# First graph: x's low parts, odd H casts, column counts and u's banks assigned anew

**Profile.** How to read it: one execution, slowest core, us unless ns; L and a number is a source line. 1 busy time by engine, 2 the same in 40 slices (tenths; PEclk the granted TensorE clock), 3 DMA queues, 4 the chain that set the end, 5 groups by cost and what they waited for, 6 DMA issues and landing times.

```text
span 729.7 us, 10151 instructions
## 1 busy us (share of the span) xinstructions
PE 709.1 (97%) x2969; PEld 545.0 (75%) x2969; DVE 520.2 (71%) x1257; ACT 331.0 (45%) x654; POOL 276.2 (38%) x335
## 2 busy tenths in 40 slices
PE   5899999999999999999999999999999999999995
PEld 4674888768886788858888588875888668885784
DVE  6839777786777966778767777778677796674625
ACT  4415276153652447343572627616375244734332
POOL 4520554115530364404533054421563035440444
PEclk9999999999999999999999999999999999999998
DMA  8617700576017540286203970067502651011001
GB/s 279 218 58 204 200 2 7 164 177 173 1 58 194 122 144 0 57 230 139 91 0 106 211 199 2 0 167 178 172 0 58 180 136 29 0 30 57 2 0 57
DMA packets 88563, 74.87 MB, mean 103 GB/s; under 512 B 69208, under 2 KB 69856, under 8 KB 88544
## 3 DMA queue, kind: packets, MB, share of 16 engines
q1 hardware_dynamic: 88544, 74.64, 37.3%
HBM read 51.52 MB, written 8.42 MB: 82 GB/s over the span
## 4 chain that ended last, share of the span: by engine, by line
PE 96%; DMA 2%; DVE 1%; issue 1%; POOL 0%; ACT 0%; POOLq 0%; DVEq 0%; SPq 0%; ACTq 0%
PE bank L869 16%; PE bank L880 16%; PE bank L785 16%; PE bank L860 15%; PE bank L840 15%; PE bank L778 14%; PE bank L750 2%; PE bank L848 1%; DMA adj_sb<-in_adj 1%; DMA dinv_row<-degrees 1%; PE bank L739 1%; DVE junk L462 1%; DVE H L444 0%; PE bank L797 0%; DMA degrees<-dinvT 0%
## 5 line engine op out<-in xcount | busy, mean ns | idle before, releaser
L785 PE MATMUL bank<-HT,mid 128*128 128x512 f32 x512 | 119.8, 394 | 2.2 <-DVE whole L509 2.2
L869 PE MATMUL bank<-feat,H 128*128 128x512 f32 x512 | 119.0, 392 | 0.0
L880 PE MATMUL bank<-mid,HT 128*128 128x512 f32 x512 | 117.4, 389 | 0.0
L785 PEld LDWEIGHTS bank<-HT,mid 128*128 128x128 f32 x512 | 97.0, 190 | 23.4 <-issue 3.0
L860 PE MATMUL bank<-w,hidT 128*128 128x257 f32 x512 | 113.9, 379 | 0.0
L840 PE MATMUL bank<-vT,w 128*128 128x512 f32 x256 | 111.3, 592 | 1.9 <-DVE vT L560 1.9
L880 PEld LDWEIGHTS bank<-mid,HT 128*128 128x128 f32 x512 | 96.1, 188 | 19.9
L869 PEld LDWEIGHTS bank<-feat,H 128*128 128x128 f32 x512 | 96.1, 188 | 19.9
L860 PEld LDWEIGHTS bank<-w,hidT 128*128 128x128 f32 x512 | 96.9, 189 | 14.9
L778 PE MATMUL bank<-feat,H 128*128 128x512 f32 x448 | 102.7, 389 | 0.0
L314 ACT ACTIVATE hidT<-bank,b1col 128x512 f32<-128x512 f32 x64 | 43.9, 685 | 126.9 <-PE bank L840 126.9
(11 more groups left out here) (80 smaller groups left out, 802.0 us busy)
## 6 DMA issues: line engine op xcount, KB each, us to landing
adj_sb<-in_adj SPq DMA_DIRECT2D x64, 512.0 KB, 5.1
x_sb<-in_x SPq DMA_DIRECT2D x32, 256.0 KB, 3.3
out<-resid SPq DMA_DIRECT2D x32, 256.0 KB, 2.8
w_row<-in_adj SPq DMA_DIRECT2D x8, 512.0 KB, 5.9
dinv_row<-degrees SPq DMA_DIRECT2D x8, 512.0 KB, 4.8
HT<-H SPq DMA_TRANSPOSE x56, 4.7
w<-in_w2t SPq DMA_DIRECT2D x1, 512.0 KB, 6.3
w<-in_w1t SPq DMA_DIRECT2D x1, 512.0 KB, 6.4
```

The costliest lines, as they stand in the source:

```text
L785: mm = nc.tensor.matmul(banks[g][:, :], mid[:, k, part * D + b * P:part * D + (b + 1) * P], HT[:, k, h * BANK:(h + 1) * BANK], start=(k == ...
L869: mm = nc.tensor.matmul(banks[P_BANK[j]][:, :], H[:, k, j * P:(j + 1) * P], feat[:, k, :], start=(k == 0), stop=(k == K - 1))
L880: mm = nc.tensor.matmul(banks[S_BANK[j]][:, :], HT[:, k, j * P:(j + 1) * P], mid[:, k, :], start=(k == 0), stop=(k == K - 1))
```

**Old kernel.**

| | before |
|---|---|
| runs, us | 730.87, 729.49, 730.51; median 730.51 |
| profiled execution, us | 731.59 |
| its span, us | 729.7 |
| PE busy | 709.1 us, 97% |
| DVE busy | 520.2 us, 71% |
| ACT busy | 331.0 us, 45% |
| POOL busy | 276.2 us, 38% |
| chain that ended last, by engine | PE 96%, DMA 2%, DVE 1%, issue 1% |
| mean granted TensorE clock | 0.994 |

**Computes.**

```python
def hypergraph_conv(x, adj, W, b):
    H = (adj != 0).astype(x.dtype)
    w = adj.reshape(N, -1)[:, :C]                       # first row of adj
    xw = jnp.einsum('ncd,hd->nch', x, W)
    Dn = jnp.einsum('nce,ne->nc', H, w)                 # 1 / Dn where > 0
    Be = H.sum(axis=1)                                  # 1 / Be where > 0
    m = Be[:, :, None] * jnp.einsum('nce,nch->neh', H, xw)
    return Dn[:, :, None] * jnp.einsum('nce,neh->nch', H, m) + b

h = layer_norm(jax.nn.relu(hypergraph_conv(x, adj, W1, b1)), gamma, beta)
x = _layernorm(x + hypergraph_conv(h, adj, W2, b2) + x)
```

**Change tried.** In the first graph, GpSimd no longer makes x's low parts and the odd blocks of H: VectorE makes the low parts after each even block, and ScalarE casts the odd blocks. VectorE no longer adds pairs of H16 blocks for the counts; TensorE counts from all eight blocks, in 64 matmuls instead of 40, ahead of u's last block instead of behind it. u's tile j goes to bank j instead of `U_BANK[j]` (2, 3, 0, 1, 4, 5, 6, 7), and the waits of v's sums for their banks follow it. The later graphs are untouched.

```diff
@@ VectorE, first graph @@
                 set_h16(0, k)
                 if k % 2 == 0:
                     even_h(0, k)
-                if k in (1, 3, 5):
-                    dve.wait_ge(h16_set, k + 1)
-                    nc.vector.tensor_tensor(pair_total[:, k // 2, :], H16[:, k - 1, :], H16[:, k, :],
-                                            ALU.add).then_inc(total_set, 1)
+                if k % 2 == 0:
+                    x_low(0, k // 2)
...
-                    combine(j, u_scaled, u_whole, banks[U_BANK[j]])
+                    combine(j, u_scaled, u_whole, banks[j if first else U_BANK[j]])
@@ ScalarE, first graph @@
             x_high(0, 0)
-            x_high(0, 1)
             for i in range(PAIRS):
                 store_turned(2 * i)
-                if 1 <= i < PAIRS - 1:
+                odd_h(0, 2 * i + 1)
+                if i + 1 < PAIRS:
                     x_high(0, i + 1)
                 store_turned(2 * i + 1)
@@ GpSimd @@
-            first_x_low(0)
-            first_x_low(1)
-            first_odd_h(1)
-            first_odd_h(3)
-            first_x_low(2)
-            first_odd_h(5)
-            first_x_low(3)
-            first_odd_h(7)
@@ TensorE, first graph @@
                         if k + 1 < K:
                             turn(k + 1)
+                        else:
+                            pe.wait_ge(turn_set, K - 1)
+                            for j in range(K):
+                                for i in range(K):
+                                    mm = nc.tensor.matmul(banks[TURN_BANK[0]][:, j:j + 1],
+                                                          H16[:, i, j * P:(j + 1) * P], ones16[:],
+                                                          start=(i == 0), stop=(i == K - 1))
+                            mm.then_inc(total_done, 1)
                         pe.wait_ge(x_lo, k // 2 + 1)
                         pe.wait_ge((h_even, h_odd)[k % 2], k // 2 + 1)
                         for j in range(LATE):
-                            mm = nc.tensor.matmul(banks[U_BANK[j]][:, :], H[:, k, j * P:(j + 1) * P],
+                            mm = nc.tensor.matmul(banks[j][:, :], H[:, k, j * P:(j + 1) * P],
                                                   feat[:, k, :], start=(k == 0), stop=(k == K - 1))
...
-                    pe.wait_ge(total_set, PAIRS - 1)
-                    pe.wait_ge(turn_set, K - 1)
-                    summands = [pair_total[:, i, :] for i in range(PAIRS - 1)] + [H16[:, K - 2, :], H16[:, K - 1, :]]
-                    for j in range(K):
-                        for i, summand in enumerate(summands):
-                            mm = nc.tensor.matmul(banks[TURN_BANK[0]][:, j:j + 1], summand[:, j * P:(j + 1) * P],
-                                                  ones16[:], start=(i == 0), stop=(i == len(summands) - 1))
-                    mm.then_inc(total_done, 1)
...
                         if k < G:
-                            pe.wait_ge(u_whole, U_BANK.index(k) + 1)
+                            pe.wait_ge(u_whole, k + 1)
```

More of the change, by code:

```diff
@@ L118, in graph_kernel @@
         banks = [ctx.enter_context(nc.psum_tensor(f"bank{i}", [P, BANK], F32)) for i in range(8)]
-        pair_total = HT16[:, 0:PAIRS - 1, :]
         turned = [banks[b][:, :].bitcast(BF16).rearrange("p (j c) -> p j c", c=P) for b in TURN_BANK]
@@ L132, in graph_kernel @@
         ident16_set, ones16_set = sem("ident16_set"), sem("ones16_set")
-        turn_done, turn_set, total_set, total_done = (sem("turn_done"), sem("turn_set"), sem("total_set"),
-                                                      sem("total_done"))
+        turn_done, turn_set, total_done = sem("turn_done"), sem("turn_set"), sem("total_done")
         dinvT_done, dinvT_set = sem("dinvT_done"), sem("dinvT_set")
@@ L285, in scale_u_lo @@
                         act.wait_ge(s_resid, n * K)
-                    nc.scalar.activation(scaled_lo[:, j % 2, :], banks[U_BANK[j]][:, D:2 * D], ACT.Copy,
+                    nc.scalar.activation(scaled_lo[:, j % 2, :], banks[j if first else U_BANK[j]][:, D:2 * D], ACT.Copy,
                                          scale=binv[:, j:j + 1]).then_inc(u_scaled, 1)
@@ L753, in graph @@
                                 mm.then_inc(u_done, 1)
-                    pe.wait_ge(total_set, PAIRS - 1)
-                    pe.wait_ge(turn_set, K - 1)
-                    summands = [pair_total[:, i, :] for i in range(PAIRS - 1)] + [H16[:, K - 2, :], H16[:, K - 1, :]]
-                    for j in range(K):
-                        for i, summand in enumerate(summands):
-                            mm = nc.tensor.matmul(banks[TURN_BANK[0]][:, j:j + 1], summand[:, j * P:(j + 1) * P],
-                                                  ones16[:], start=(i == 0), stop=(i == len(summands) - 1))
-                    mm.then_inc(total_done, 1)
                     pe.wait_ge(turn_set, K)
                     for j in range(LATE, K):
-                        if U_BANK[j] == TURN_BANK[0]:
+                        if j == TURN_BANK[0]:
                             pe.wait_ge(count_set, K)
                         for k in range(K):
-                            mm = nc.tensor.matmul(banks[U_BANK[j]][:, :], H[:, k, j * P:(j + 1) * P],
+                            mm = nc.tensor.matmul(banks[j][:, :], H[:, k, j * P:(j + 1) * P],
                                                   feat[:, k, :], start=(k == 0), stop=(k == K - 1))
@@ L794, in graph @@
                             pe.wait_ge(beta_set, HB)
-                            pe.wait_ge(u_whole, U_BANK.index(6) + 1)
+                            pe.wait_ge(u_whole, 6 + 1)
                             for b in range(HB):
@@ L801, in graph @@
                             pe.wait_ge(dinv_set, 1)
-                            pe.wait_ge(u_whole, U_BANK.index(7) + 1)
+                            pe.wait_ge(u_whole, 7 + 1)
                             nc.tensor.transpose(banks[7][0:K, 0:P], dinv[:], ident[:]).then_inc(dinvT_done, 1)
```

**Outcome.** The kernel needs nearly the same time, 0.45% less.

The changed kernel took 727.01 us (median of six runs, 726.28 to 727.65) against 730.69 us before (six runs, 729.49 to 731.21). The ratio is 0.9955, with a 95% interval of 0.9942 to 0.9969: faster by 3.7 us by the medians, by 3.3 us by the ratio, and by 2.3 to 4.2 us by its interval.

The account below looks back on a forecast made before the run. TensorE was taken to bound the program (97% busy). Counts +0.6, waits -2.2 and clock -1.7 summed to -3.3 us, about 727.2 us, range 726.0 to 728.9.

Parts of the forecast that it names:

- TensorE bounds the stretch, and what is saved there passes through to the end: Whole program: TensorE 97% busy; first-graph savings pass on through the dinv transpose, the degrees round trip and z.
- Moving x's low parts and the odd H casts off GpSimd brings nothing: Start of first graph: first H16 compare falls from 1.38 to 0.69 us, paying for x's low part; no gain.
- 24 more count matmuls cost 0.6 us and yet bring the first tile earlier: Before u's last block: 64 count matmuls take 1.6 us, not 1.01; first combined tile some 0.8 us earlier.
- u's own banks and the earlier tiles return 2.2 us of waits: Start of v: TensorE's waits of 1.28 and 0.96 us vanish, as tiles arrive ahead of use; 2.2 us returned.
- Without the gaps the clock doesn't fall, worth 1.7 us: After v's waits: matmuls take 230 ns instead of 276 as the granted clock stays up; 1.7 us saved.
- The way to the other side: Ramp: ScalarE's casts cost TensorE about 2 us, clock falls ahead of z for 1.7; about 731 us; slower 0.04.

**Why the prediction was right.**

The cause, outright: the kernel got 3.7 us faster, by the medians, because TensorE no longer stands still where v begins in the first graph. Two waits of 1.28 and 0.96 us are gone from the trace, and so is the fall of its clock behind them, by which v's first 40 matmuls had taken 11.19 us instead of 9.33. The changed kernel pays 0.58 us of that for 24 more count matmuls. Forecast were 727.2 us (3.3 us less, as +0.6 for the counts, -2.2 for the waits, -1.7 for the clock); measured were 727.01.

- *TensorE bounds the stretch, and what is saved there passes through to the end: right.* In the two traces z starts 4.21 us earlier and the span is 4.3 us shorter.
- *Moving x's low parts and the odd H casts off GpSimd brings nothing: right.* Moved alone, they gave a ratio of 1.0000 (0.9991 to 1.0009). With GpSimd's work given back to it, the changed kernel had 0.9943 (0.9926 to 0.9960), no worse than the 0.9955 of the change as it is. The first H16 compare did go from 1.38 to 0.69 us, and the low part of x used the time, as forecast.
- *24 more count matmuls cost 0.6 us and yet bring the first tile earlier: right.* They cost 0.58 us. The first combined tile starts at 28.14 us instead of 28.70, 0.56 us earlier; 0.8 was forecast, and u ran 0.3 us later up to the counts. With the counts put back behind u's last block a wait of 0.94 us returned.
- *u's own banks and the earlier tiles return 2.2 us of waits: right, and it takes both.* With the old banks put back one wait of 0.98 us returned; with own banks alone in the kernel before, 0.94 us was left.
- *Without the gaps the clock doesn't fall, worth 1.7 us: the mechanism is right, but the size is not a fixed one.* When useless matmuls filled the two waits in the kernel before, its next 38 matmuls took 8.87 us instead of 10.49 while v's start did not move, and none of 12 runs had the low mean clock that goes with the fall. But the forecast took one profiled execution for all. In a later set of runs, on one chip, only 10 of 30 runs of the kernel before had that low clock (0.994 or 0.995), with a median of 730.88 us; 18 runs with 0.996 or 0.997 had a median of 729.30 us. Where the fall rarely occurs the change is worth about 1.6 us less.
- *Not foreseen:* in the two traces the second block of u took 0.41 us longer, and the round trip of the inverse degrees 0.88 us less. The load at its end took from 3.41 to 4.37 us over the eight traced kernels: 3.73 with useless matmuls in the two waits, 3.41 with x's low parts and the odd H casts alone moved, 3.47 in the changed kernel with GpSimd's work given back. So no part of the change is shown to set it, and what does stays open.
- *Luck in the number:* the forecast lies 0.2 us from the median, its terms less near to the traces (-3.3 against -4.21 us). The traced execution of the kernel before had the fall and the longest of these loads, and took 731.59 us, 0.9 us above its median. Four of the six runs of the kernel before took 730.51 us or more, near the later runs with the low clock (730.66 us and more); their own clocks are not known. On the chip where 10 of 30 runs had the low clock, the median before was 729.67 us; there the gain should have been smaller than the forecast, which counts the fall in full, but the changed kernel was not measured there.
- *The way to the other side did not come.* It was that ScalarE's casts hold TensorE up in u, for some 2 us, and that the clock falls at the wait ahead of z. TensorE ran through u without a gap, and behind the wait of 1.0 us ahead of z the clock stayed at 1.00.

The clock in rows: before, TensorE stood still for 1.28 us, worked for two matmuls, stood still for 0.96 us, and the window from 35 to 40 us then shows a granted clock of 0.69, a mix of the full 2.4 GHz and the lower 1.2: from 36 to 38 us it was 0.50. After, it did not stand still there and the window shows 1.00. The Trainium skill, page "TensorE: Matmul & The Clock Gate", section "What's actually happening", says that the clock has these two levels and that activity decides between them. The trace agrees (0.50 behind the waits, 1.00 with useless matmuls in them). The Trainium skill says in that section, too, that the number of slow matmuls at a kernel's start varies from run to run of the same kernel; no run here shows that, since each kernel was traced once.

VectorE in rows: H16's first compare took 1.38 us beside GpSimd's subtraction, and 0.69 us with GpSimd idle. The Trainium skill, page "SBUF — State Buffer", section "SBUF: two separate sides", says that VectorE and GpSimd share a pair of SBUF ports, which for some VectorE operations one of the two engines holds at a time. The trace agrees as far as these two durations go. TensorE got little of it: VectorE spent the time on x's low part, and the second block's transposes started at 9.26 us instead of 9.37.

**What to carry to other kernels.**

A wait of TensorE between two stages can have two prices: its length, and, in some executions, matmuls at half the clock behind it. Both are read from the rows behind the wait, but the second should be weighed by how often it occurs, which the mean clock of the single runs tells. Two short waits in a row may need two repairs (here earlier counts and other banks), and each alone leaves one wait standing. Freeing GpSimd, which nothing on the chain waited for, was worth nothing measurable here, although it made one operation of its neighbour VectorE twice as fast.

**What the runs showed of the hardware beyond what was expected.**

- By the mean clock of its runs, the same kernel on the same chip had the fall behind 2.24 us of waits in some executions (10 of 30) and not in others; with 1.6 us at stake, this one switch parts most of the runs of the kernel before into those near 729.3 and those near 730.9 us.
- A wait's length alone does not decide it: in the trace of the kernel before, the clock fell behind waits of 1.28 and 0.96 us with two matmuls between them, and stayed at 1.00 behind the single wait of 1.9 us ahead of z (to 64 us at least).
- The granted clock does not show the slow start: in the ramp the first six 128x512 matmuls of u took 2.67 us (445 ns each) in every trace where they are on the chain, and later sixes 1.44 us (240 ns), while the windows view shows 1.00 from the start. How soon the faster pace came differed: u's second block took 1.44 us in the kernel with GpSimd's work given back, 2.02 in the changed kernel, 2.22 in the one with the counts behind.
